# The per-head bias moved from the attention's eviction to the values, on one core

### Which function is being tuned?

```python
def _gat_layer(h, mask, b):
    scores = jnp.einsum('...nd,...md->...nm', h, h)
    scores = jnp.where(mask, scores, NEG)
    attn = jax.nn.softmax(scores, axis=-1)
    return jnp.einsum('...nm,...md->...nd', attn, h) + b
B, N, C = x.shape                      # 8, 2048, 64
H, D, _ = Wh.shape                     # 4, 64
mask = graph + jnp.eye(N, dtype=graph.dtype) > 0
h = jnp.einsum('bnc,hdc->bhnd', x, Wh)
out_h = _gat_layer(h, mask[None, None], bh[None, :, None, :])
cat = jnp.transpose(out_h, (0, 2, 1, 3)).reshape(B, N, H * D)
z = jax.nn.leaky_relu(cat, negative_slope=0.2)
h2 = jnp.einsum('bnk,dk->bnd', z, Wo)
out2 = _gat_layer(h2, mask[None], bo)
z2 = jax.nn.leaky_relu(out2, negative_slope=0.2)
...
out = (z2 - mu) * jax.lax.rsqrt(var + LN_EPS) * gamma + beta
```

### What does the change do?

The scores' operands are laid out anew: the keys stay a stack of head and remainder (`k_both`), while the queries come as two operands, the head twice (`q_head`) and the remainder twice (`q_tail`). The matmuls keep their number and shapes; the loads of an instance go from four DMAs (512, 256, 256 and 512 KB) to six (four of 256 KB, two of 512 KB). The bias of a head is no longer added at the eviction of layer 1, but to `h` in the projection: VectorE adds it to the product in PSUM and writes f32 (`value_sum`), GpSimd splits that into an f16 head and remainder (`value_parts`), and these are stored to `h_d` in place of the head and remainder that the turning uses. GpSimd runs the value step of a unit two units later. At the eviction one VectorE product of 128x256 takes the place of four operations of 128x64, and two gates ahead of them go. GpSimd's copy of the bias for all instances goes too.

```diff
--- before.py
+++ after.py
@@ -23,7 +23,7 @@
 EPS = 1e-5
 LAYER1 = B * H
 INSTANCES = LAYER1 + B
-OPERAND_DMAS = 4
+OPERAND_DMAS = 6
 G = 4
 UNITS = B * NT // G
 FINISH_STEPS = 42
@@ -72,9 +72,9 @@
         half_neg = sb("half_neg", [P, NT], F32)
 
         operands = sb("operands", [P, 3, 2, N], F16)
-        hi_lo = operands[:, 0]
-        lo_hi = operands[:, 1]
-        bias = operands[:, 2].rearrange("p u n -> p (u n)").bitcast(F32).rearrange("p (i d) -> p i d", d=D)
+        q_head = operands[:, 0]
+        q_tail = operands[:, 1]
+        k_both = operands[:, 2]
         v_parts = sb("v_parts", [P, 2, NT * P], F16)
         scores = sb("scores", [P, 2, N], F32)
         probs = sb("probs", [P, 2, N], F32)
@@ -91,7 +91,7 @@
         adj_slot = scores[:, :, :].bitcast(I32)
         h_hi = probs[:, :, :].rearrange("p u n -> p (u n)").bitcast(F16)
         h_lo = operands[:, 0:2].rearrange("p a u n -> p (a u n)")
-        shifted = operands[:, 2, 0, 0:2 * BD]
+        shifted = k_both[:, 0, 0:2 * BD]
         a_in = v_parts[:, :, :].rearrange("p u n -> p (u n)").bitcast(F32)
         work = probsT[:, 0].rearrange("p a k n -> p (a k n)").bitcast(F32).rearrange("p (k n) -> p k n", k=4)
         work2 = outs[:, :, :].rearrange("p u n -> p (u n)").rearrange("p (k n) -> p k n", k=4)
@@ -257,7 +257,7 @@
         def within(k):
             return not isinstance(k, int) or 0 <= k < UNITS
 
-        ones16 = operands[:, 2, 1, 0:P]
+        ones16 = k_both[:, 1, 0:P]
         TURN_BANK = (4, 5, 6, 5)
 
         def high_bank(half):
@@ -270,6 +270,12 @@
         def out_slot(tt):
 
             return ps[:, 6 + tt // 4 % 2, tt % 4 * D:(tt % 4 + 1) * D]
+
+        def value_sum(u):
+            return scores[:, u, N // 2:N]
+
+        def value_parts(u):
+            return outs[:, u, :].bitcast(F16)
 
         def products(u):
 
@@ -405,9 +411,9 @@
                 for j in range(NT // G):
                     u = j % 2
                     k = b * (NT // G) + j
-                    sp.wait_ge(sem("p1_lo"), k + 1)
+                    sp.wait_ge(sem("p1_value_lo"), k + 1)
                     sp.dma_start(h_d[:, bass.ts(b, H), j * G * P:(j + 1) * G * P],
-                                 h_parts(u).rearrange("p (h n) -> p h n", h=H)).then_inc(sem(f"h_stored{u}"), 16)
+                                 value_parts(u).rearrange("p (h n) -> p h n", h=H)).then_inc(sem(f"h_stored{u}"), 16)
                     sp.wait_ge(sem("p1_hT_a"), k + 1)
                     sp.wait_ge(sem("p1_hT_b"), k + 1)
                     sp.dma_start(hT_d[bass.ts(b, H * P), j * G * P:(j + 1) * G * P].rearrange("(h q) n -> q h n", h=H),
@@ -419,12 +425,12 @@
             def load_part(i, parity, k):
 
                 s = sem(f"operands{parity}")
-                if k == 3:
+                if k == 5:
                     sp.dma_start(v_parts[:, parity, :], h_d[:, i, :] if isinstance(i, int) else h_d[:, bass.ds(i, 1), :]).then_inc(s, 16)
                     return
-                to, row, at, rows_ = ((hi_lo, 0, 0, P), (lo_hi, 0, D, D), (lo_hi, D, 0, D))[k]
-                at = i * P + at
-                sp.dma_start(to[row:row + rows_, parity, :],
+                to, half, part, rows_ = ((q_head, 0, 0, D), (q_tail, 0, 1, D), (k_both, 0, 0, P), (q_head, 1, 0, D), (q_tail, 1, 1, D))[k]
+                at = i * P + part * D
+                sp.dma_start(to[half * D:half * D + rows_, parity, :],
                              hT_d[at:at + rows_, :] if isinstance(i, int) else hT_d[bass.ds(at, rows_), :]).then_inc(s, 16)
 
             for i in range(2):
@@ -588,9 +594,25 @@
                 gate(pool, "pool")
                 pool.tensor_tensor(x_parts(u)[:, :, 1, :], x1, x_parts(u)[:, :, 0, :], ALU.subtract).then_inc(sem("x1_lo"), 1)
 
-            pool.tensor_copy(bias.rearrange("p (b h) d -> p b (h d)", h=H),
-                             bh_rows[:, :, :].rearrange("p (o h) d -> p o (h d)", o=1).to_broadcast([P, B, H * D])).then_inc(sem("bias_made"), 1)
-            units(pool, part_step)
+            def value_step(k, u):
+                pool.wait_ge(sem("p1_value"), k + 1)
+                gate(pool, "pool")
+                since(pool, sem(f"h_stored{u}"), stores(k, u))
+                gate(pool, "pool")
+                v = value_sum(u).rearrange("p (s h d) -> p s h d", s=G, h=H)
+                pool.tensor_copy(by_tiles(value_parts(u), 0), v).then_inc(sem("p1_value_hi"), 1)
+                pool.wait_ge(sem("p1_value_hi"), k + 1)
+                gate(pool, "pool")
+                pool.tensor_tensor(by_tiles(value_parts(u), 1), v, by_tiles(value_parts(u), 0), ALU.subtract).then_inc(sem("p1_value_lo"), 1)
+
+            def p1_step(k, u):
+                part_step(k, u)
+                if within(k - 2):
+                    value_step(k - 2, u)
+
+            units(pool, p1_step)
+            value_step(UNITS - 2, 0)
+            value_step(UNITS - 1, 1)
 
             def layer1_step(g, i, t, p, back):
                 u = 1 - t % 2
@@ -740,9 +762,9 @@
                     for q in range(2):
                         o = ps[:, 2 * c + q, :]
                         w = slice((2 * c + q) * BANK, (2 * c + q + 1) * BANK)
-                        k = col(hi_lo[:, parity], t, P)
-                        pe.matmul(o, k, hi_lo[:, parity, w], start=True, stop=False)
-                        last = pe.matmul(o, k, lo_hi[:, parity, w], start=False, stop=True)
+                        k = col(k_both[:, parity], t, P)
+                        pe.matmul(o, k, q_head[:, parity, w], start=True, stop=False)
+                        last = pe.matmul(o, k, q_tail[:, parity, w], start=False, stop=True)
                     last.then_inc(sem(f"l2_scores{c}"), 1)
 
                 new, old = tile(1), tile(2)
@@ -816,8 +838,8 @@
                         since(pe, sem(f"masked{half}"), g)
                         for b in (2 * half, 2 * half + 1):
                             w = slice(b * BANK, (b + 1) * BANK)
-                            pe.matmul(ps[:, b, :], hi_lo[:, p, t * P:(t + 1) * P], hi_lo[:, p, w], start=True, stop=False)
-                            scored = pe.matmul(ps[:, b, :], hi_lo[:, p, t * P:(t + 1) * P], lo_hi[:, p, w], start=False, stop=True)
+                            pe.matmul(ps[:, b, :], k_both[:, p, t * P:(t + 1) * P], q_head[:, p, w], start=True, stop=False)
+                            scored = pe.matmul(ps[:, b, :], k_both[:, p, t * P:(t + 1) * P], q_tail[:, p, w], start=False, stop=True)
                         scored.then_inc(sem(f"scores{half}"), 1)
                     if turning:
                         if half == 0:
@@ -1100,6 +1122,10 @@
             def p1_step(k, u):
 
                 dve.wait_ge(sem("p1_hi"), k + 1)
+                since(dve, sem("p1_value_lo"), k - 1)
+                dve.tensor_tensor(value_sum(u).rearrange("p (s h d) -> p s h d", s=G, h=H), products(u),
+                                  bh_rows[:, :, :].rearrange("p (o h) d -> p o h d", o=1).to_broadcast([P, G, H, D]),
+                                  ALU.add).then_inc(sem("p1_value"), 1)
                 dve.tensor_tensor(by_tiles(h_parts(u), 1), products(u), by_tiles(h_parts(u), 0), ALU.subtract).then_inc(sem("p1_lo"), 1)
                 if within(k - 1):
                     copy_hT(k - 1, 1 - u)
@@ -1177,17 +1203,13 @@
                     dve.wait_ge(sem("weighed"), g - 3)
                     dve.wait_ge(sem("inverse"), old * 4 + k + 1)
                     if k == 0:
-                        gate(dve, "dve")
                         since(dve, sem(f"z_stored{held}"), (old - held) * 8)
-                    gate(dve, "dve")
-                    for tt in range(4 * k, 4 * k + 4):
-                        added = dve.scalar_tensor_tensor(outs[:, held, tt * D:(tt + 1) * D], out_slot(tt), row_inv[:, held, tt:tt + 1],
-                                                         bias[:, old, :] if isinstance(old, int) else bias[:, bass.ds(old, 1), :].rearrange("p o d -> p (o d)"),
-                                                         ALU.mult, ALU.add)
-                    added.then_inc(sem("out_copied"), 1)
+                    dve.tensor_tensor(outs[:, held, k * 4 * D:(k + 1) * 4 * D].rearrange("p (t d) -> p t d", d=D),
+                                      ps[:, 6 + k % 2, 0:4 * D].rearrange("p (t d) -> p t d", d=D),
+                                      row_inv[:, held, k * 4:(k + 1) * 4].rearrange("p (t o) -> p t o", o=1).to_broadcast([P, 4, D]),
+                                      ALU.mult).then_inc(sem("out_copied"), 1)
 
             dve.wait_ge(sem("mask_ready"), NT)
-            dve.wait_ge(sem("bias_made"), 1)
             unrolled(dve, layer1_step)
 
             def copy_zT(k, u):
```

### Where does the old version spend its time?

One profiled execution on the slowest core, in us unless ns is written; L12 is line 12 of the kernel. 1 busy time (PEld: TensorE's weight loads), 2 busy tenths in 40 slices (PEclk: granted clock), 3 DMA queues, 4 the chain that ended last, 5 costly groups with the idle time before them and its releaser, 6 DMA issues. The chain is left out here.

```text
span 3352.2 us, 127058 instructions
## 1 busy us (share of the span) xinstructions
PE 3066.7 (91%) x49399; PEld 2295.4 (68%) x49399; DVE 2766.2 (83%) x5392; ACT 2336.7 (70%) x2678; POOL 2507.0 (75%) x1828
## 2 busy tenths in 40 slices
PE   3874599999999999999999999999996699999997
PEld 3433477777777777777777777777765577777775
DVE  5486488888888888888888888888876699999998
ACT  1104577777777777777777777777765588888886
POOL 1023189999999899999999999999986346676776
PEclk7887899999999999999999999999998899999998
DMA  5104879989999998999898899989966533333331
GB/s 205 66 0 150 285 134 164 164 154 170 167 156 161 165 164 157 161 166 161 156 170 166 156 163 167 161 158 174 163 124 209 189 123 125 118 135 119 134 120 73
DMA packets 1189157, 507.55 MB, mean 151 GB/s; under 512 B 1090718, under 2 KB 1148508, under 8 KB 1186588
## 3 DMA queue, kind: packets, MB, share of 16 engines
q1 hardware_dynamic: 1187564, 497.60, 69.9%
q0 software_dynamic: 1200, 3.93, 0.3%
HBM read 102.12 MB, written 62.91 MB: 49 GB/s over the span
## 5 line engine op out<-in xcount | busy, mean ns | idle before, releaser
L605 POOL TENSOR_TENSOR mask_slot<-probs 128x1024 f16<-128x1024 f32 x1024 | 1916.2, 1893 | 221.7 <-ACT probs L962 146.5
L962 ACT ACTIVATE probs<-scores,shifted_max 128x2048 f32<-128x2048 f32 x512 | 1026.1, 2004 | 177.0 <-DVE shifted_max L1165 172.9
L1160 DVE CUSTOM_DVE_ANT_0 scores<-ps,mask 128x1024 f32<-128x1024 f32 x512 | 625.8, 1222 | 206.6 <-PE ps L820 204.7
L819 PE MATMUL ps<-operands 128*128 128x512 f16 x2048 | 778.2, 380 | 12.4 <-DMA v_parts<-h_d 11.3
L820 PE MATMUL ps<-operands 128*128 128x512 f16 x2048 | 777.5, 380 | 0.0
L967 ACT COPY probsT<-ps 128x1024 bf16<-128x1024 bf16 x512 | 518.1, 1012 | 352.3 <-PE ps L828 352.3
L1160 DVE CUSTOM_DVE_ANT_0 scores<-ps,mask,neg_max 128x1024 f32<-128x1024 f32 x512 | 657.4, 1284 | 99.7 <-issue 52.8
L828 PEld LDWEIGHTS ps<-ident,probs 128*128 128x128 bf16 x8192 | 519.6, 98 | 291.9 <-issue 157.6
L828 PE MATMUL ps<-ident,probs 128*128 128x128 bf16 x8192 | 623.7, 219 | 5.8 <-DVE probsT L1169 3.6
L839 PE MATMUL ps<-v_parts,probsT 128*128 128x64 f16 x8192 | 548.0, 193 | 0.0
L838 PE MATMUL ps<-v_parts,probsT 128*128 128x64 f16 x8192 | 547.6, 193 | 0.0
(11 more groups left out here) (169 smaller groups left out, 4545.2 us busy)
## 6 DMA issues: line engine op xcount, KB each, us to landing
mask_slot<-mask SPq DMA_DIRECT2D x129, 512.0 KB, 2.9
operands<-hT_d SPq DMA_DIRECT2D x40, 512.0 KB, 4.2
operands<-hT_d SPq DMA_DIRECT2D x80, 256.0 KB, 4.0
v_parts<-h_d SPq DMA_DIRECT2D x40, 512.0 KB, 4.6
scores<-in_adj SPq DMA_DIRECT2D x16, 1024.0 KB, 4.8
h_d<-probs SPq DMA_DIRECT2D x32, 512.0 KB, 3.5
hT_d<-probs SPq DMA_DIRECT2D x32, 512.0 KB, 2.8
probsT<-mask_slot SPq DMA_TRANSPOSE x1024, 3.5
```

Of the source, the lines that this page charges most:

```text
L605: pool.tensor_tensor(low[:, u, w], probs[:, u, w], high[:, u, w], ALU.subtract).then_inc(sem(f"low{half}"), 1)
L819: pe.matmul(ps[:, b, :], hi_lo[:, p, t * P:(t + 1) * P], hi_lo[:, p, w], start=True, stop=False)
L962: act.activation(probs[:, 1 - u, :], scores[:, 1 - u, :], ACT.Exp, bias=shifted_max[:, 1 - u:2 - u], scale=-1.0, accum_out=row_sum[:, held ...
L1160: dve.tensor_tensor_reduce(scores[:, u, w], ps[:, 2 * c:2 * c + 2, :].rearrange("p a n -> p (a n)"), mask[:, t * N + c * 2 * BANK:t * N + ...
```

### How long did it take before?

| what | before |
|---|---|
| median of 3 runs | 3353.93 us (3350.61 to 3356.42) |
| profiled execution | 3353.93 us, span 3352.2 us |
| busy PE / DVE / ACT / POOL | 91% / 83% / 70% / 75% |
| DMA, mean | 151 GB/s |

### Did it help?

The kernel now needs 1.2% more time.

| what | before | after |
|---|---|---|
| median of 4 runs | 3352.80 us (3350.61 to 3356.42) | 3392.09 us (3389.44 to 3395.71) |
| ratio | | 1.0116, 95% interval 1.0099 to 1.0135 |
| profiled execution, span | 3352.2 us | 3384.0 us |

The kernel is 39 us slower. The profiled execution of after took 3385.7 us, less than the median, so its trace shows 32 us of the 39.

What follows compares the result with a forecast made beforehand. TensorE was taken to bound layer 1 and GpSimd the changed projection. Projection 45, tail 6, loads 1.5, bias copy -1.9 and eviction -5 summed to +46 us: 3400 us, range 3377 to 3425.

Steps and rivals of the forecast that it cites:

- GpSimd would become the limit of the projection: Projection: GpSimd, given a cast and a subtraction per unit, becomes the limit; 32 times 1.4 us is 45 us more.
- 5.1 us for a unit: Projection: GpSimd needs 4.9 us a unit, about 5.1 with its waits, where a unit ran at 3.7 us.
- The cast was put at 1.4 us: Projection, GpSimd: 128x1024 cast, between four times 413 ns and half of 1.89 us for 2048 elements, say 1.4 us.
- the subtraction was put at 1.89 us: Projection, GpSimd: the 128x1024 subtraction takes the 1.89 us of an existing operation of the same shape.
- a third gap of 0.18 us: Projection: three gaps of 0.18 us between GpSimd's operations, 0.54 us of the 4.9 us a unit.
- 0.2 us of further waits: Projection: GpSimd's waits raise its unit from 4.9 to about 5.1 us.
- The tail of 6 us behind the last unit: After the projection's last unit: two value steps and the store precede the first operand load, about 6 us more.
- 1.5 us for their issue at the start: First operand loads: two more loads add 1.5 us.
- nothing in layer 1: Layer 1: each head's loads grow from 1.5 to 2.0 MB, DMA share already 0.94; no time booked.
- The eviction was booked at 5 us: Layer 1: one VectorE product replaces four; TensorE is the limit and waits for almost nothing, so only 5 us saved.
- 90 us in the prediction: Layer 1 eviction: 128 times 0.7 us, 90 us of VectorE time, is freed.
- hidden stalls of VectorE: Layer 1: stalls the busy share hides; 0.13 us of 512 steps returns, 67 us, about 3338 us; faster 0.06.

### Why was the prediction right, and which of its terms were not?

The main cause of the slower kernel is the value step that the projection got. The change gives GpSimd a cast of 128x1024 (1.04 us) and a subtraction of 128x1024 (2.12 us) in each of 32 units. Its work in a unit then is 0.40 + 0.67 + 1.04 + 2.12 us and two gaps of 0.18, and the trace shows a unit of 4.5 us where it was 3.7; ScalarE's last head of h starts at 426.0 in place of 399.6 us. With the value step alone taken out of the changed kernel (and with it the head bias) the ratio to the kernel before fell from 1.0116 to 1.0035, so the step costs 0.8%, 27 us of the 39; in the traces layer 1's first scores came 25 us earlier. With the cast moved to ScalarE, and ScalarE's wait for the store of the values moved from ahead of the head of h to ahead of that cast, all of the value step still done, a unit took 3.57 us and the kernel came to 1.0018. So the price was where the work stood and what waited for it, not the work.

Point by point:

- That GpSimd would become the limit of the projection was right. Taking ScalarE's wait for the store away left the unit at 4.48 us, so the store was not what set it. What the prediction didn't see is a second limit close behind: with the cast off GpSimd and that wait left in place, the unit was still 4.40 us, 1.04 of them ScalarE's wait for the store.
- The size of that term was too large. The prediction had 5.1 us for a unit, and the trace shows 4.5; 32 times 0.6 us is 19 us too much. No single figure explains it. The cast was put at 1.4 us and took 1.04, but the subtraction was put at 1.89 us and took 2.12, so the two together were only 0.13 us too dear. The rest is a third gap of 0.18 us that the trace doesn't have, 0.2 us of further waits that it doesn't have either, and about 0.1 us by which the records of neighbours overlap. The cast also shows why four small ones are a poor price for a large one: 256 elements a partition took 0.40 us and 1024 took 1.04, not 1.6.
- The Trainium skill, "GPSIMD Engine Reference", section 4.1, says that GpSimd is about twice as slow as VectorE for elementwise work on two inputs and close to line rate for one input. The trace agrees roughly: the subtraction of 128x1024 took 2.12 us on GpSimd and one of that shape out of PSUM 1.21 us on VectorE, 1.75 times as long, while the cast took 1.04 us.
- The tail of 6 us behind the last unit was too large too. From the last head of h to the first operand load it grew by 1.3 us, because the value steps ran beside the turning and storing of the last unit.
- The loads were the other way off, and by as much. The prediction booked 1.5 us for their issue at the start and nothing in layer 1. The run with six loads, 2.0 MB and no value step (1.0035) was 0.63%, 21 us, slower than the kernel before with the new eviction alone (0.9972). Six loads with the bytes as before cost nothing (0.9950), so it is the 0.5 MB more of each instance or the new layout, which no run tests apart; the scores' matmuls took 379 ns in both. It shows in three places: the wait for the first operands of layer 1 (11.3 before, 15.1 us after), the same and the wait behind it at the start of layer 2 (6.4 + 8.9 before, 8.8 + 11.1 us after), and in layer 1, where the queue that also carries the turning of the low part is now busy 96.0% and was busy 90.7%. The waits at the two starts are about 8 us of it in these traces. Layer 1 took 2106 us in the mean of two traces with 1.5 MB and the new eviction and 2116 in the mean of five with 2.0 MB. TensorE's waits for the turning transfers, from 450 to 2500 us, were 8.7, 13.5 and 4.9 us in the three traces with 1.5 MB and 14.0 to 19.8 in the five with 2.0 MB. Their means differ by 7.6 us, most of the 10, but the nearest two are only 0.5 us apart, so that these waits are the price in layer 1 is likely and not shown.
- The eviction was booked at 5 us, and alone it gave 9 (5 to 13). VectorE's time that it frees was overstated, 90 us in the prediction and 56 in the traces (108.8 to 53.0 us), because four operations of 275 ns in a row overlap and take 0.85 us and not 1.1. That little of it would come back was right: in 400 us of layer 1 TensorE was busy 398 us before and 395 after, at full granted clock. Against this the prediction had set hidden stalls of VectorE, 67 us of layer 1, as the strongest way to a faster kernel; the 9 us leave no room for them.

So the total of 3400 us against 3392 was close by luck in its size: two errors of some 20 us, the value step too dear and the loads too cheap, cancelled. The direction was not luck, as the value step alone costs 27 us. The parts are 27 for the value step, 21 for the loads and the layout and -9 for the eviction. They are differences of neighbouring ratios, so that they add up to 39 us follows from how they are taken and is no further test.

### What carries over to other kernels?

Before moving work out of a stage where one engine is full, list for the stage that receives it each engine's work per turn, and price an operation by one of its own size and kind, not by small ones added up. When the limit there is found, look for the second one: with the cast moved off GpSimd alone the unit went from 4.5 to 4.4 us, and with the wait for the store lifted as well to 3.57. A wait that was needed by the old data path (ScalarE's for the store of h, once the store reads another buffer) should be looked for in every such change, and bytes added to a queue that is already 90.7% busy are not free because each load is prefetched: with 0.5 MB more an instance, and the layout that needs it, the kernel was 21 us slower.

### What did the runs show that I had not expected?

Cutting the operand loads of 1.5 MB into six of 256 KB did not slow the kernel: with the new eviction it took 0.9950 of the kernel before (0.9934 to 0.9967), against 0.9972 (0.9960 to 0.9984) with four loads of 256 and 512 KB. In the profiled executions TensorE's waits for the turned low part were 4.9 us in place of 13.5, and layer 1 took 2101.9 in place of 2110.3 us. The intervals of the two ratios overlap a little, and the kernel before, also with four loads, waited 8.7 us. So that small loads are better is not shown.
